# Splitting a five-step vector chain over two slots of a pipelined attention kernel, and centring output weights two chunks earlier

**Profiler page.** The page is one execution under the profiler, slowest core; times in us unless marked ns, Lnnn a source line. Parts: engine busy times, 40 slices in busy tenths (PEclk is TensorE's granted clock), DMA queues, the critical chain, the costliest instruction groups (busy, mean ns, idle before and its releaser), DMA issues.

```text
span 475.6 us, 14553 instructions
## 1 busy us (share of the span) xinstructions
PE 418.5 (88%) x5610; PEld 277.2 (58%) x5610; DVE 336.1 (71%) x666; ACT 273.3 (57%) x680; POOL 287.7 (60%) x426
## 2 busy tenths in 40 slices
PE   2889999799465697999899999999999999999994
PEld 1645555455232465666666666666666667677652
DVE  7687777575777457668778777778777787784453
ACT  1355555545000365677676766777767677688933
POOL 6024444253300356687777877778778778789944
PEclk9999999999675589999999999999999999999999
DMA  7617789999599719679598797897987976418201
GB/s 222 175 47 225 229 254 278 324 274 229 184 178 198 157 37 169 119 139 171 147 159 151 156 166 150 153 168 163 152 159 164 177 149 127 135 49 251 86 12 44
DMA packets 86088, 77.59 MB, mean 163 GB/s; under 512 B 8835, under 2 KB 82948, under 8 KB 86020
## 3 DMA queue, kind: packets, MB, share of 16 engines
q1 hardware_dynamic: 80164, 70.73, 66.8%
q10 hardware_dynamic: 5856, 5.94, 6.2%
HBM read 54.81 MB, written 21.57 MB: 161 GB/s over the span
## 4 chain that ended last, share of the span: by engine, by line
PE 52%; DVE 13%; issue 6%; ACT 1%; POOL 0%; POOLq 0%; DVEq 0%; ACTq 0%
PE psV L816 12%; PE psB L803 11%; DVE nmax L925 7%; PE psA L773 7%; PE psY L896 6%; PE psY L856 4%; PE psT L863 3%; PE psA L780 3%; PE psX L846 1%; DVE osum L989 1%; PE psX L907 1%; PE psX L871 1%; DVE nshift L941 1%; PE psA L880 1%; DVE rden L992 1%
## 5 line engine op out<-in xcount | busy, mean ns | idle before, releaser
L1087 ACT ACTIVATE prob<-psB 128x512 f32<-128x512 f32 x256 | 139.4, 598 | 63.3 <-PE psB L803 63.0
L925 DVE TENSOR_REDUCE nmax<-psA 128x4 f32<-128x768 f32 x120 | 114.4, 953 | 55.6 <-PE psA L780 55.5
L1160 POOL TENSOR_SCALAR_AFFINE_SELECT prob<-prob 128x512 f32<-128x512 f32 x128 | 81.5, 637 | 83.7 <-ACT prob L1087 83.1
L816 PE MATMUL psV<-prob,v_st 128*17 128x128 f32 x2048 | 83.5, 277 | 1.4 <-issue 1.4
L1164 POOL TENSOR_SCALAR_AFFINE_SELECT prob<-prob 128x512 f32<-128x512 f32 x128 | 84.7, 662 | 0.0
L803 PE MATMUL psB<-q_st,k_st 113*128 113x128 bf16 (+1 forms) x1024 | 81.7, 224 | 1.0 <-issue 1.0
L803 PEld LDWEIGHTS psB<-q_st,k_st 113*128 113x128 bf16 (+1 forms) x1024 | 59.1, 99 | 28.7 <-issue 24.5
L1133 POOL TENSOR_TENSOR rs<-ss,minus_half 128x1 f32<-128x1 f32 x99 | 59.1, 609 | 11.6 <-ACT squares L1071 11.6
L773 PE MATMUL psA<-k_st,q_st 49*64 49x192 bf16 x960 | 44.9, 262 | 21.7 <-DVE nmax L925 14.6
L432 POOL TENSOR_TENSOR part<-left,part 128x1024 bf16<-128x1024 f32 x16 | 34.1, 2128 | 48.7 <-DVE part L359 48.7
L816 PEld LDWEIGHTS psV<-prob,v_st 128*17 128x17 f32 x2048 | 46.5, 97 | 23.4 <-issue 19.8
(11 more groups left out here) (150 smaller groups left out, 665.2 us busy)
## 6 DMA issues: line engine op xcount, KB each, us to landing
k_st<-k_parts SPq DMA_DIRECT2D x26, 288.0 KB
v_st<-v_rows SPq DMA_DIRECT2D x16, 408.0 KB, 7.5
q_parts<-part SPq DMA_DIRECT2D x16, 384.0 KB, 3.8
k_parts<-part SPq DMA_DIRECT2D x8, 768.0 KB, 4.2
q_st<-q_parts SPq DMA_DIRECT2D x26, 192.0 KB
k_st<-k_parts SPq DMA_DIRECT2D x26, 192.0 KB
v_rows<-vrow SPq DMA_DIRECT2D x8, 544.0 KB, 6.1
xin<-in_L_attn_x SPq DMA_DIRECT2D x33, 128.0 KB, 6.3
```

What stands on the lines that cost most here:

```text
L816: op = nc.tensor.matmul(b["psV"][32 * hq:32 * hq + DV, g * P:g * P + P], v_st[:, r, j + t, 4 * g + hq, :], prob[:, g, hq, t, :], start=(t ...
L925: nc.vector.tensor_reduce(out=nmax[:, fp, j, :].rearrange("p (a h) -> p a h", a=2)[:, :, 2 * g:2 * g + 2], in_=psum[:, :, 0:2 * AW].rearra ...
L1087: nc.scalar.activation(prob[:, g, 2 * (u % 2):2 * (u % 2) + 2, :, :].rearrange("p h t n -> p (h t n)"), b["psB"][u % 2][:, :], ACT.Exp).th ...
L1160: nc.gpsimd.affine_select(out=prob[:, g, :, 0, :], in_=prob[:, g, :, 0, :], pattern=[[0, 4], [-1, P]], compare_op=ALU.is_ge, fill=0.0, bas ...
```

**Old kernel.**

- median of 3 runs: 478.86 us (477.83 to 481.07)
- the profiled execution's own time: 477.33 us
- its span: 475.6 us
- mean granted TensorE clock: 0.955 of full speed
- TensorE matmul busy: 418.5 us (88%)
- VectorE busy: 336.1 us (71%)
- ScalarE busy: 273.3 us (57%)
- GpSimd busy: 287.7 us (60%)

**Task.**

```python
def _global_local_mask(seq_len):          # WINDOW = 64, GLOBAL_IDX = [0]
    ...
    allowed = (jnp.abs(i - j) <= WINDOW) | row_global[:, None] | row_global[None, :]
    return allowed
q, k, v = ...                             # x @ W + b, split into 16 heads
scores = jnp.einsum('bqhd,bkhd->bhqk', q, k) * scale
scores = jnp.where(allowed[None, None], scores, -jnp.inf)
attn = jax.nn.softmax(scores, axis=-1)
out = jnp.einsum('bhqk,bkhd->bqhd', attn, v).reshape(B, S, D) @ Wo + bo
...
y = jnp.real(jnp.fft.ifft(jnp.einsum('bnd,do->bno', jnp.fft.fft(x, axis=-1), w), axis=-1)) + bias
...
x = x + _layernorm(attention(_layernorm(x)))
x = x + _layernorm(ffn(_layernorm(x)))
```

**Modification.** In stage 2 the five steps stood together in slot 0 of every even tile, between the reduction of that slot and the division (osum, rden, on). Now the first three steps, which make hilo, come one slot earlier, at the end of slot 3 of the odd tile. The other two, shift and earg, are a function of their own and come in slot 1 of the even tile, after the feed-forward scaling (yff). In the lead-in of stage 2 the two functions are called one after the other, as before. In stage 1, centre_weights (ten VectorE instructions on the output weights and biases) is called at the start of chunk 5, ahead of the norm of chunk 6, instead of in the middle of chunk 7.

```diff
+S_KEY0 = NG + 1
...
         def body(c, par, use, last):
+            if c == N1 - 3:
+                centre_weights()
             if not (last and par == 1):
                 norm(c + 1, 1 - par, use + par)
...
-                if last and par == 1 and w == 0:
-                    centre_weights()
...
             f, fp = i * RING + km // BF, km // BF % 2
             after(dve, "a_read", NG * (i * BODY + km) + NG)
-            less = ngsc[:, bass.ds(i * BODY + km - 1, BF), :]
-            nc.vector.tensor_tensor(nshift[:, :, :], nmax[:, fp], less, ALU.min).then_inc(s["shift_step"], 1)
+            nc.vector.tensor_tensor(nshift[:, :, :], nmax[:, fp], less(i, km), ALU.min).then_inc(s["shift_step"], 1)
             after(dve, "shift_step", 5 * f + 1)
             nc.vector.tensor_copy(hilo[:, fp, :, 0, :], nshift[:, :, :]).then_inc(s["shift_step"], 1)
             after(dve, "shift_step", 5 * f + 2)
             nc.vector.tensor_tensor(hilo[:, fp, :, 1, :], nshift[:, :, :], hilo[:, fp, :, 0, :], ALU.subtract)\
                 .then_inc(s["shift_step"], 1)
+
+        def less(i, km):
+
+            return ngsc[:, bass.ds(i * BODY + km - 1, BF), :]
+
+        def shift_key0(i, km):
+
+            f, fp = i * RING + km // BF, km // BF % 2
             after(dve, "shift_step", 5 * f + 3)
             nc.vector.tensor_tensor(shift[:, :, :], hilo[:, fp, :, 0, :], hilo[:, fp, :, 1, :], ALU.add)\
                 .then_inc(s["shift_step"], 1)
             after(dve, "shift_step", 5 * f + 4)
             after(dve, "eg_done", f - 1)
-            nc.vector.tensor_tensor(earg[:, fp], shift[:, :, :], less, ALU.subtract).then_inc(s["shift_step"], 1)
+            nc.vector.tensor_tensor(earg[:, fp], shift[:, :, :], less(i, km), ALU.subtract).then_inc(s["shift_step"], 1)
...
-                if g == 0 and (k - 1 + LEAD) % BF == BF - 1 and not (first and k == 0) and (k == 0 or ahead(k - 1, last)):
-                    find_shifts(i, k - 1 + LEAD)
             if (k := at(slot, S_DIV, first, last)) is not None:
...
+            if (k := at(slot, S_KEY0, first, last)) is not None and k % BF == BF - 1 and (k < 0 or ahead(k, last)):
+                shift_key0(i, k + LEAD)
             if (k := at(slot, S_ATT, first, last)) is not None:
...
+            if main(slot):
+                k, g = main(slot)
+                if g == NG - 1 and (k + LEAD) % BF == BF - 1 and ahead(k, last):
+                    find_shifts(i, k + LEAD)
             if (k := at(slot, S_X1, first, last)) is not None:
...
             if m % BF == BF - 1:
                 find_shifts(0, m)
+                shift_key0(0, m)
```

**Predicted.** TensorE was taken to set stage 2's pace, except in slot 1 of even tiles, where it waits for VectorE. From 478.9 us, 13 (loop) and 1 (stage 1) were subtracted: 464.9 us, range 460.5 to 471.5 us.

**Outcome.** The edit saved 3.0% of the run time.

The changed kernel takes 463.88 us (median of four runs, 462.35 to 468.88) against 479.25 us before (four runs, 477.83 to 481.07). The ratio is 0.9695, with a 95% interval of 0.9612 to 0.9779.

What follows compares the result with a forecast made beforehand.

Steps and rivals of the forecast that it cites:

- The gain per frame and the sum: Stage 2, slot 1 of even tiles: 2.78 us falls to 1.74, 1.04 us per frame; whole kernel 464.9 us.
- the loop's term: Stage 2 loop: 14 turns at 1.04 us give at most 14.6 us, counted as 13 us.
- The three steps in slot 3: End of slot 3, stage 2: the first three shift steps take about 0.83 us and just fit 0.89 us of idle time.
- The two steps in slot 1: Slot 1 behind yff: about 0.45 us in 0.39 us idle, may push the reduction 0.1 us, needed only 0.9 us later.
- The centring: Stage 1: centre_weights costs nothing in chunk 5; 2.0 of its 3.48 us gained, 1.0 us kept by the end.
- The other side: Stage 2: three steps outlast slot 3's idle time, two delay slot 2; 0.3 us more per frame, 483 us; chance 0.03.

**Why the prediction was right, and where its sizes were off.**

**The main cause.** In slot 0 of every even tile, five dependent VectorE steps stood ahead of the division, and by that ahead of the next reduction of psA, for which TensorE waits before it fills psA again. Slot 1 of even tiles lasted 2.75 us (median) where odd tiles take 1.74 us. With the steps split and moved it lasts 1.74 us in both. The view of waits shows only part of this price: over twelve of these slots TensorE's waits for the maxima and for the divided tile add up to 9.1 us (6.3 and 2.8), while the slots are 12.1 us longer. Over the 14 even tiles of the loop these slots add up to 38.66 us before and 24.70 us after, 14.0 us less. With the split alone, and the centring of weights left in its old place, the kernel was 0.9708 of the one before (0.9636 to 0.9779), 14.0 us by the median of that chip: the split is the gain.

**The gain per frame and the sum.** The prediction read 1.04 us per frame off two slots of the trace, counted 13 us for 14 turns of the loop (at most 14.6) and 1.0 us for stage 1, and said 464.9 us. The time was 463.88 us, and the loop's term 14.0 us. The price was right, at 1.01 us by the medians, but that the count came so close is partly luck: only twelve tiles gained it (12.1 us). A tile near the loop's start gave 1.85 us (3.81 to 1.96), and the first one nothing.

**The three steps in slot 3.** The prediction said that the three steps, moved to the end of slot 3 of the odd tile, take 0.83 us and just fit into 0.89 us of idle time. That they cost nothing was right: the next reduction, in slot 0, starts 0.52 us after its fill of psA, as before. The size was wrong. From the start of the first to the end of the third they take 1.00 us (299.24 to 300.24), since the first takes 0.56 us, as GpSimd's product gpart (299.11 to 299.76) runs beside it. They fit with nothing to spare: the first starts 0.09 us before the instruction ahead of it ends (299.33), and the third ends 0.03 us after the reduction's start (300.21).

**Why the split was needed.** The prediction counted VectorE's steps at the length that they had in slot 0 and left GpSimd out. That was its missing term, and the same mistake, carried on, made me expect, before the runs, that all five steps could stand in slot 3 at no cost. With all five there the kernel was 0.9913 of the one before: the last two took 0.55 us each beside GpSimd's selects, in place of 0.19, the reduction of slot 0 came 1.14 us late, and slots 0 and 1 grew to 2.73 and 2.44 us (medians). With the same five steps in the same place, but with the last two rewritten to read one operand (the subtraction in the second left out), they took 0.22 us each, slot 1 was 1.74 us, and the kernel was 0.9654 of the one before. So the length of the chain is not the limit; the wait of these two-operand steps for GpSimd is. The Trainium skill states it under "SBUF — State Buffer", section "Who interferes with whom": "A DVE instruction with two SBUF inputs contends with a GpSimd instruction that reads SBUF", and a reduction on trn2 does not contend. This case's traces agree on both: 0.55 against 0.19 us for the additions, and 220 to 223 ns for all sixteen reductions.

One operand alone does not save a step, though. The cast, the second of the five, reads one operand; in the changed kernel's loop it once started inside a select (173.26 to 173.89), and took 0.55 us in place of 0.18:

```profile
173.38 0.55 DVE L943 CAST hilo<-nshift 128x32 bf16<-128x32 f32 x1
```

The old place had a share of this too. In the kernel before, the first of the five steps stands inside a select (310.00 to 310.64) and takes 0.35 us, and the product that ends the division (on) was pushed into another, and took 0.88 us; in the changed kernel the product is over (302.26) before the select starts (302.63), and takes 0.42 us. The rows are of the kernel before:

```profile
310.33 0.35 DVE L941 TENSOR_TENSOR nshift<-nmax,ngsc 128x32 f32<-128x32 f32 x1
...
311.49 0.43 DVE L989 TENSOR_TENSOR osum<-psT,gpart 128x272 f32<-128x272 f32 x1
...
312.22 0.64 POOL L1164 TENSOR_SCALAR_AFFINE_SELECT prob<-prob 128x512 f32<-128x512 f32 x1
312.25 0.88 DVE L994 TENSOR_TENSOR on<-osum,rden 128x256 f32<-128x256 f32 x1
...
313.05 0.95 DVE L925 TENSOR_REDUCE nmax<-psA 128x4 f32<-128x768 f32 x1
```

So the late start of the reduction in slot 1, 1.16 us (313.05 against its fill's 311.37 + 0.52), is about the five steps' 1.16 us (310.33 to 311.49), less the 0.38 us of idle time that stands there without them, plus 0.46 us of this wait, less 0.08 us by which the reduction's start overlaps the product's end. The prediction laid all of it on the steps themselves; as it took the price from the slots, its sum did not suffer.

**The two steps in slot 1.** The last two steps, moved behind the feed-forward scaling in slot 1, were said to be harmless at about 0.45 us. They take 0.41 us (303.91 to 304.32): of GpSimd's work they stand beside a product on 128x1 elements alone (rs, 303.82 to 304.36), and neither is held up. The next reduction stands 0.93 us behind its fill both before and after, and slot 2 lasts 2.52 us (median) against 2.55 us before.

**The centring.** Centring the output weights in chunk 5 was said to be free there and to give 2.0 us at the end of stage 1, of which 1.0 us is kept. The first two are shown: it fills a wait for x, whose idle time falls from 4.16 to 1.40 us, and the next statistics start at 88.23 us as against 88.20. From the first split of the last chunk to the first instruction of stage 2 it is then 9.66 us, against 11.65 before. What the end keeps stays open: with the centring alone the kernel was 0.9992 of the one before, 0.9952 to 1.0032, from 2.3 us faster to 1.5 us slower.

**The other side.** The way to a slower kernel was that the steps outlast slot 3 and only move the delay. The changed kernel escapes it, but the mechanism is real: it is what happened with all five steps in slot 3, which gave back 10 of the 14 us.

**What to carry to other kernels.**

Price a chain of small vector steps by the slot that it lengthens on the engine that sets the pace, not by its busy time; then look for a slot where that engine asks for the vector result later than it comes. Before small two-operand steps are moved there, look at what GpSimd runs in that stretch, since an addition of 0.19 us became 0.55 us beside a select; where it can't be avoided, a reduction over the two halves, which reads one operand, was not held up here, while a cast was. A variant with fewer operands prices such a wait, even where it cannot be used, as here, where it left out a subtraction. Compare the same slot over all tiles when whole times of one kernel differ by 1%: here the slots repeated to 0.01 us in undisturbed tiles, while a single stop of TensorE and the lower clock behind it cost one execution 5.0 us.

**What was not expected of the hardware.**

VectorE's two-operand steps on 128x32 elements took 0.19 us alone. Those that started well inside one of GpSimd's selects (128x512), or inside its product gpart (128x272), ended 0.03 to 0.05 us after it, so that they took 0.35 us where the select had 0.31 us left (at 310.33 in the kernel before) and 0.55 us where it had about 0.5. Beside GpSimd's product rs on 128x1 elements they took 0.19 us, and a reduction on 128x64 bf16 elements took 0.22 us inside the selects. It also works the other way: with the last two steps as reductions, the division's product started at 338.45 us, and the select that started 0.10 us later took 0.83 us in place of 0.64. And TensorE stood still for up to 2.5 us in the middle of the changed kernel's loop, for nothing that the profile shows, and ran at a granted clock of 0.50 a little later. What makes these stops was not tried.
